# The feed-forward's first product in three bf16 products, of tokens that GpSimd splits

**Profiler page.** How to read it: one execution, slowest core, us unless ns; L and a number is a source line. 1 busy time by engine, 2 the same in 40 slices (tenths; PEclk the granted TensorE clock), 3 DMA queues, 4 the chain that set the end, 5 groups by cost and what they waited for, 6 DMA issues and landing times. The chain is left out here.

```text
span 1664.8 us, 32607 instructions
## 1 busy us (share of the span) xinstructions
PE 1440.9 (87%) x10442; PEld 882.7 (53%) x10442; DVE 1274.7 (77%) x3680; ACT 890.0 (53%) x1757; POOL 819.6 (49%) x1229
## 2 busy tenths in 40 slices
PE   0379899999999999998984987999997887999997
PEld 0355344444444334333332436888885335888886
DVE  7884777877877777887763766888886766888886
ACT  8844566566566666665562544444443544444441
POOL 0020333333333333333331669878873668878873
PEclk9989999999999999999995989999998988999998
DMA  3020111111111111111104000000001000000001
GB/s 121 2 79 19 29 53 53 52 51 51 45 51 45 38 46 51 51 37 41 47 8 123 20 21 13 1 2 1 1 14 32 7 1 1 1 1 2 1 8 45
DMA packets 70318, 52.52 MB, mean 32 GB/s; under 512 B 10049, under 2 KB 68673, under 8 KB 69826
## 3 DMA queue, kind: packets, MB, share of 16 engines
q1 hardware_dynamic: 70210, 51.18, 11.0%
HBM read 17.06 MB, written 8.39 MB: 15 GB/s over the span
## 5 line engine op out<-in xcount | busy, mean ns | idle before, releaser
L686 ACT ACTIVATE p_sb<-tile_ps 128x1024 f32<-128x1024 f32 x320 | 327.2, 1023 | 199.7 <-PE tile_ps L1210 199.7
L537 POOL TENSOR_SCALAR_AFFINE_SELECT p_sb<-p_sb 128x256 f32<-128x256 f32 (+1 forms) x448 | 192.4, 445 | 431.9 <-ACT p_sb L686 428.2
L968 DVE CUSTOM_DVE_ANT_0 fill_ps<-fill_ps,mask_bf 128x512 f32<-128x512 f32 (+1 forms) x512 | 309.2, 648 | 57.6 <-PE fill_ps L1175 53.8
L1227 PE MATMUL o_ps<-p_sb,v_aug 128*32 128x512 f32 (+3 forms) x2048 | 194.5, 454 | 2.3 <-POOL p_sb L537 2.3
L1888 PE MATMUL z_ps<-fold,dft 128*128 128x128 f32 x1536 | 186.0, 279 | 9.2 <-POOL fold L1495 9.2
L1888 PEld LDWEIGHTS z_ps<-fold,dft 128*128 128x128 f32 x1536 | 180.6, 195 | 10.5 <-POOL fold L1495 9.6
L962 DVE TENSOR_REDUCE mx<-fill_ps 128x4 f32<-128x1024 f32 (+1 forms) x128 | 122.1, 954 | 30.9 <-PE fill_ps L1180 30.9
L1851 PE MATMUL z_ps<-ew,xmT 128*128 128x512 f32 x256 | 145.3, 695 | 0.0
L1210 PE MATMUL tile_ps<-qs,ks 64*128 64x512 bf16 (+3 forms) x1024 | 126.1, 304 | 18.9 <-ACT p_sb L686 18.4
L1502 POOL TENSOR_TENSOR yb<-yT,bias_y 128x512 f32<-128x512 f32 x64 | 84.7, 1323 | 112.4 <-DVE yT L1779 112.4
L1175 PE MATMUL fill_ps<-ks,qs 62*128 62x512 bf16 (+3 forms) x1024 | 134.2, 299 | 4.8 <-DMA ks<-parts 2.7
(11 more groups left out here) (191 smaller groups left out, 2860.8 us busy)
## 6 DMA issues: line engine op xcount, KB each, us to landing
qs<-parts SPq DMA_DIRECT2D x96, 128.0 KB, 2.4
ks<-parts SPq DMA_DIRECT2D x96, 128.0 KB, 2.4
x_sb<-in_x SPq DMA_DIRECT2D x16, 256.0 KB, 2.7
x_scratch<-x SPq DMA_DIRECT2D x16, 256.0 KB, 2.3
qs<-mrow SPq DMA_DIRECT2D x128, 4.0 KB
xin<-x_scratch SPq DMA_DIRECT2D x16, 128.0 KB, 2.2
xin<-x_scratch SPq DMA_DIRECT2D x32, 64.0 KB, 2.1
out<-res SPq DMA_DIRECT2D x16, 128.0 KB, 1.9
```

Source lines behind the costliest of these rows:

```text
L537: last = nc.gpsimd.affine_select(out=blk, in_=blk, compare_op=ALU.is_ge, fill=0.0, base=0, pattern=[[0, 4 if i == 4 else 2], [way, P]], ch ...
L686: nc.scalar.activation(p_sb[:, k % 2, i], tile_ps[:, :, :], ACT.Exp).then_inc(exped, 1)
L968: last = nc.vector.tensor_tensor_reduce(src, src, mask_bf[:, qb % 2, S - width:S], 1.0, LOWEST, ALU.add, ALU.max, mx[:, g % 2, 2 * b + pr, ...
L1227: last = mm(o_ps[32 * j:32 * j + 32, i * P:S], v_aug[ppar][:, i, pk * HG + j, :], p_sb[:, pk % 2, t, b, col:col + S - i * P], start=i == 0 ...
```

**Timings so far.**

- time, median of 3 runs: 1665.43 us (1664.6 to 1670.61)
- profiled execution: its own time: 1666.55 us
- profiled execution: its span: 1664.8 us
- busy over the span: TensorE, VectorE, ScalarE, GpSimd: 1440.9, 1274.7, 890.0, 819.6 us
- busy from 130 to 860 us (730 us): TensorE, VectorE, ScalarE, GpSimd: 675.54, 562.05, 436.84, 252.89 us
- granted TensorE clock from 130 to 860 us: 1.00 of full
- the first product (L1130), its 128 matmul records: 592 to 1221 ns, median 697
- TensorE idle ahead of the first product, until VectorE's `rest`, ScalarE's `hT`, VectorE's `mrow`: 16.7, 9.6, 9.4 us
- TensorE idle ahead of `pv` (L1227) until GpSimd's masks, over the span: 2.3 us
- GpSimd idle until ScalarE's `p_sb` is there (130 to 860 us): 420.2 us

**Reference program.**

```python
def _quantize(W):
    gamma = jnp.mean(jnp.abs(W))
    return jnp.clip(jnp.round(W / (gamma + EPS)), -1.0, 1.0)
Wq1 = _quantize(W1)                    # 512 x 128, every element -1, 0 or 1
Wq2 = _quantize(W2)
h = jax.nn.relu(jnp.einsum('bsd,fd->bsf', x, Wq1) + b1)
out = jnp.einsum('bsf,df->bsd', h, Wq2) + b2
...
xn = _layernorm(x, axis=-1)
x = x + _L0_attn_ref(xn, ...) + _L0_ffn_ref(xn, ...)   # 16 causal heads of width 8, ALiBi
xn = _layernorm(x, axis=-1)
x = x + _L1_attn_ref(xn, ...) + _L1_ffn_ref(xn, ...)   # four S4D layers; one of 8 experts
```

**Patch.** W1's quantised signs are written to a bf16 tile `w1s` instead of back to `w1`. GpSimd splits the transposed normalised tokens of the next sequence, `xnT`, into three bf16 parts in `x3`: a rounded copy, a subtraction that leaves the rest, a rounded copy of the rest, and a second subtraction. These four operations are jobs of steps 0 to 3 of unit 3. Each of the four first products of a sequence becomes three bf16 products of 512 columns, accumulated in PSUM.

```diff
+        w1s = sb("w1s", [P, FF], BF16)
...
+        x3 = sb("x3", [P, 3, S], BF16)
+        x3_rest = sb("x3_rest", [P, S])
...
             if g == 3:
                 if nxt:
                     m[0].append(("stack", 1))
                     m[1].append(("v", 0))
                 if back:
                     m[2].append(("oT", 0)), m[3].append(("out", 0))
                 if nxt2:
                     m[1].append(("ln", 0)), m[4].append(("lnx", 0))
+                if nxt:
+                    for i in range(4):
+                        m[i].append(("split", i))
...
                     self.clear_v(1)
+                    for i in range(4):
+                        self.split(0, 0, i)
...
+                def split(self, n, par, i):
+                    src, at_n = xnT[:, par], at(n, 1, 1)
+                    if i == 0:
+                        pool.wait_ge(xT_taken, at_n)
+                        if not (isinstance(n, int) and n < 1):
+                            pool.wait_ge(ffn1_put, at(n, NF, 0))
+                        pool.nop(nofuse=True)
+                        nc.gpsimd.tensor_copy(x3[:, 0, :], src).then_inc(x3_high, 1)
+                    if i == 1:
+                        pool.wait_ge(x3_high, at_n)
+                        nc.gpsimd.tensor_tensor(x3_rest[:, :], src, x3[:, 0, :], ALU.subtract).then_inc(x3_left, 1)
+                    if i == 2:
+                        pool.wait_ge(x3_left, at_n)
+                        pool.nop(nofuse=True)
+                        nc.gpsimd.tensor_copy(x3[:, 1, :], x3_rest[:, :]).then_inc(x3_mid, 1)
+                    if i == 3:
+                        pool.wait_ge(x3_mid, at_n)
+                        nc.gpsimd.tensor_tensor(x3[:, 2, :], x3_rest[:, :], x3[:, 1, :], ALU.subtract).then_inc(x3_ready, 1)
...
+                            if kind == "split":
+                                self.split(n + 1, 1 - par, i)
...
-                        last = nc.vector.tensor_scalar(w, w, MAGIC, -MAGIC, ALU.add, ALU.add)
+                        last = nc.vector.tensor_scalar(w1s[:, :] if k == 0 else w, w, MAGIC, -MAGIC, ALU.add, ALU.add)
...
-                        mm(misc_ps[:, :], w1[:, i * P:(i + 1) * P], xnT[:, xpar], start=True, stop=True).then_inc(ffn1_put, 1)
+                        pe.wait_ge(x3_ready, at(m, 1, 1))
+                        for part in range(3):
+                            last = mm(misc_ps[:, :], w1s[:, i * P:(i + 1) * P], x3[:, part, :], start=part == 0, stop=part == 2)
+                        last.then_inc(ffn1_put, 1)
```

More of the change, by code:

```diff
@@ L248, in conv_and_attention @@
         x_biased = sem("x_biased")
+        x3_high, x3_left, x3_mid, x3_ready = sem("x3_high"), sem("x3_left"), sem("x3_mid"), sem("x3_ready")
         ffn2_put, ffn2_taken = sem("ffn2_put"), sem("ffn2_taken")
```

**Forecast.** TensorE's fixed order of work was taken to bound most steps of the attention stage. 1665.4 - 15 (shorter products) + 21 (waits for late masks) = 1671 us, with 1650 to 1690 us in 8 of 10 cases.

**After the run.** Run time went up by 0.65%.

| | before | after |
|---|---|---|
| time, median of 7 runs | 1665.43 us (1663.9 to 1670.61) | 1675.45 us (1673.62 to 1680.23) |
| profiled execution: its own time | 1666.55 us | 1680.11 us |
| ratio, 95% interval | | 1.0065 [1.0048, 1.0082] |
| span of the profiled execution | 1664.8 us | 1678.3 us |
| TensorE busy, 130 to 860 us | 675.54 us | 659.56 us |

The kernel became 10.0 us slower; the forecast was 6 us slower. The profiled execution of the kernel after is one of its slowest, 4.7 us above the median, so the losses read from its trace are a little too large. The trace also lacks 32 of the 192 matmul records of the new product, so TensorE's busy time after the change reads low. The last row of the table is read from the starts of ScalarE's exponentials, of which a sequence has twenty, five to a unit.

The account below looks back on a forecast made before the run.

Parts of the forecast that it names:

- late masks against a shorter product: Attention stage: about 15 us gained on TensorE's feed-forward products, about 21 us lost to waits for GpSimd's last masks.
- The new product is shorter: Feed-forward on TensorE: three bf16 products replace each of 64 fp32 ones, 0.3 us less each, 19 us, about 15 counted.
- The splits delay the last masks: GpSimd, unit 3: last mask ends at 409.1 instead of 406.14; TensorE waits about 1.9 us in fifteen sequences.
- 0.5 us of each wait would be absorbed by slack behind it: TensorE after the mask wait: perhaps 0.5 us of each 1.9 us is taken from a following wait; about 21 us lost.
- The strongest way to the other side: Masks' delay absorbed by cheaper splits or later slack, leaving about 1652 us; chance of faster by over 0.5%: 0.27.

**Why the prediction was right, and where its sizes were off.**

The main cause of the 10.0 us is the place of GpSimd's split operations: they stand behind its wait for VectorE's variance and ahead of the last masks of unit 3. So in unit 0 of the next sequence TensorE waits for those masks, VectorE is late as well, and TensorE's clock then falls to half; together this loses more than the shorter products gain. With the same splits moved to the steps in which GpSimd waits for VectorE's variance, the kernel takes 1644.28 us instead of 1675.45.

The forecast had this mechanism, late masks against a shorter product, and the right direction. That it came within 4.5 us is in part luck: the gain and the loss were both sized too low, and in the loss two errors cancelled before the clock was added.

- **The new product is shorter.** Forecast was 0.3 us each, 19 us for 64, of which 15 us would count. Measured: units 1 and 2 of a sequence become 1.28 us shorter, 0.32 us per product, and with the splits left out the kernel takes 1645.64 against 1664.67 us. All 19.0 us count. The forecast held TensorE for 0.76 us per three products, and in the trace the next product starts 0.76 us behind them (487.88 to 488.64). The term was sized too low, because I took part of it for hidden behind waits on the shared PSUM bank. TensorE still waits there for VectorE's `rest` (0.35 us ahead of one product before the change, 0.36 us in a trace with the new ones), but its own shorter time comes through in full, and ScalarE's wait for the product fell too, from 38.1 to 18.4 us over the stage.
- **The splits delay the last masks.** The forecast counted GpSimd's operations behind its wait for the variance and had the last mask end 1.9 us too late for the weighted sum, in fifteen sequences. Measured: waits for masks in fourteen, thirteen of 1.22 to 1.55 us and one of 0.54; the fifteenth has none, since no variance is waited for ahead of it. Over the stage it is 19.9 us, and 2.3 us before. The weighted sum starts 1.54 us later against its scores than before. The subtraction was cheaper than taken (1.16 for 1.27 us), the copy nearly as taken (0.61 for 0.65).
- **0.5 us of each wait would be absorbed by slack behind it.** This step failed. With five products of no use that keep TensorE busy in the wait, which remove the clock's part, unit 0 is still 1.49 us longer than before. The slack was TensorE's wait for VectorE's row maxima, 0.51 us in the kernel before, and 0.46 us of it was still there with these products, since VectorE had become late too: its scaling of `xn` now runs while GpSimd works, and one took 707 ns instead of 343. So TensorE's last wait in this step is for VectorE and not for the masks. An estimate from the rows: late masks alone would have cost 1.54 - 0.51, about 1.0 us in this step, and VectorE's lateness alone about 1.5; no run took one of them away alone.
- **The two errors cancelled.** The forecast lost 1.9 - 0.5 = 1.4 us per sequence, and with the clock held up the traces show 1.49: the wait was taken too long and the slack never helped.
- **The clock was left out of the forecast.** After the wait the granted clock is 0.50 for about 3.4 us. With TensorE kept busy in the wait, the kernel takes 1666.77 instead of 1675.45 us, unit 0 12.19 instead of 13.08 us in the profiled executions. This is 8.7 us that the forecast had nowhere; the intervals leave some 4 to 13 us.
- **The sum.** Forecast: 15 us gained, 21 us lost, 6 us slower. Measured: 19.0 us gained (the products alone), and 1675.45 - 1645.64 = 29.8 us lost, of which 21.1 us stay with the clock held up and 8.7 us are the clock. Both terms were too small, the gain by 4 us and the loss by 9, so the total is off by only 4.5.

The strongest way to the other side, in which slack takes up the masks' delay and 1652 us remain (by the forecast's own gain it is 1650), did not come. It comes with the work in another place, and goes further, to 1644.28 us: ahead of the last mask before `rstd` GpSimd waits 1.39 us and ahead of `rstd` 2.84 us, and the four operations (0.61 + 1.16 + 0.61 + 1.16 = 3.54 us) fit into that.

A rival stays open: that the harm comes through VectorE, slowed by GpSimd's work beside it, as much as through the masks. In the new place the scaling of `xn` takes 341 ns again and the masks are in time again, so the kernel with the early splits speaks for neither. What is shown is that the amount of GpSimd's work is not the cause: it does the same operations there, and the loss is gone.

**What to carry to other kernels.**

When work is given to an engine that is half idle, list that engine's operations from its last real wait to the next thing it delivers to another engine, and put the new work before that wait, not behind it: here the same 3.5 us of work per sequence cost 30 us over the kernel in one place and nothing measurable in the other. Look also at what the other engines do beside the new work: here VectorE's scaling took twice as long and used up the slack that was counted on. A wait on TensorE has a price beyond its length: look at the granted clock in the microseconds that follow it. Here its fall added 8.7 us to a loss of 21.1. Where such a wait can't be removed, idle products in its place may be worth their instructions; here they made the kernel 8.7 us faster.

**What the runs showed of the hardware that was not expected.**

In the kernel after, a TensorE wait of 1.49 us, with another of 0.56 us some 2 us before it, was followed by a fall of the clock from 2.4 to 1.2 GHz, and the low level lasted about 3.4 us while the engine was busy again. The stretches (length, busy us and instructions of TensorE, its weight loads, VectorE, ScalarE and GpSimd, then the granted TensorE clock, DMA share and GB/s):

```profile
458.00:460.00 2.00, 1.44 (x13) 0.76 (x14) 2.00 (x5) 0.63 (x1) 2.00 (x6) 1.00 0.42 126
...
462.00:465.00 3.00, 3.00 (x13) 0.32 (x13) 2.93 (x10) 0.28 (x1) 1.44 (x2) 0.50 0.00 0
...
466.00:468.00 2.00, 2.00 (x19) 0.95 (x20) 1.50 (x6) 1.44 (x2) 0.28 (x1) 1.00 0.07 19
```

It does not fall every time: behind the first two waits for masks (1.22 and 1.26 us) there is no such stretch, behind one of 0.54 us, with 0.77 us for a DMA just ahead, there is one. With the splits kept and the fp32 product of before, it fell behind 7 of 13 waits of 1.39 to 1.66 us; waits of 1.53 us stand on both sides. The Trainium skill, "TensorE: Matmul & The Clock Gate", Part 1, says that the gate has two levels, half and full, and that the engine's recent activity chooses between them; the trace agrees, with 0.50 and 1.00, and with idle products of TensorE in the wait it stays at 1.00.

VectorE's scaling from SBUF to SBUF took twice as long while GpSimd was at work. The timeline rows of the four of one sequence, before:

```profile
406.47 1.11 DVE L927 TENSOR_SCALAR xn<-x_sb,mv,rstd 128x128 f32<-128x128 f32 x4
```

After the change they take 2.62 us; the row of one sequence, and VectorE's group in the stage, which is 15.5 us before, 343 ns each:

```profile
459.66 2.62 DVE L961 TENSOR_SCALAR xn<-x_sb,mv,rstd 128x128 f32<-128x128 f32 x4
...
L961 DVE TENSOR_SCALAR xn<-x_sb,mv,rstd 128x128 f32<-128x128 f32 x56 | 36.3, 707 | 0.0
```

In the three kernels with the splits in the late place it is 704 to 707 ns, in the three without them there 341 to 343. VectorE's `rest`, which reads PSUM, kept its time (692 ns in both). The Trainium skill, "GPSIMD Engine Reference", section 1, says that GpSimd shares its SBUF interfaces with VectorE and contends with VectorE's instructions in a two-port mode or with two SBUF inputs; the 343 and 707 ns fit that, though the traces do not show in which mode an instruction ran. GpSimd's own operations did not grow: a masking took 446 ns on the mean, 444 before.
